# An attention FM kernel: two fills gathered from the given table, four gathers in flight, both copies of the joined table stored together

**Profile.** The page is one execution under the profiler, slowest core; times in us unless marked ns, Lnnn a source line. Parts: engine busy times, 40 slices in busy tenths (PEclk is TensorE's granted clock), DMA queues, the critical chain, the costliest instruction groups (busy, mean ns, idle before and its releaser), DMA issues.

```text
span 822.5 us, 26357 instructions
## 1 busy us (share of the span) xinstructions
PE 766.0 (93%) x10550; PEld 277.5 (34%) x10550; DVE 720.4 (88%) x1226; ACT 629.7 (77%) x674; POOL 547.5 (67%) x537
## 2 busy tenths in 40 slices
PE   0458998999999999999999999999999999999998
PEld 0123233333333333333333333333333333333332
DVE  3357889899999999999999999999999999999994
ACT  0246777788988878889888788888887888888785
POOL 5467667777776676667666766676667667766720
PEclk9979999999999999999999999999999999999999
DMA  7933251111111111111111111111111111111000
GB/s 235 249 53 25 23 24 29 27 26 23 25 22 23 20 24 23 23 23 24 22 22 19 26 22 22 24 23 22 23 20 24 23 22 25 22 22 22 12 0 2
DMA packets 20029, 27.57 MB, mean 34 GB/s; under 512 B 10026, under 2 KB 10148, under 8 KB 20004
## 3 DMA queue, kind: packets, MB, share of 16 engines
q0 software_dynamic: 16896, 17.07, 16.6%
q1 hardware_dynamic: 2165, 9.94, 3.2%
q10 hardware_dynamic: 942, 0.22, 0.1%
HBM read 20.59 MB, written 6.61 MB: 33 GB/s over the span
## 4 chain that ended last, share of the span: by engine, by line
PE 83%; DMA 9%; POOL 5%; issue 2%; ACT 0%; DVE 0%; ACTq 0%; POOLq 0%
PE Z L627 50%; PE SG L644 25%; DMA rows<-table,joint_idx 5%; POOL rows L328 5%; PE SG L658 4%; PE Z L589 4%; DMA rows<-in_L_rec_emb_v_dram,idx 4%; DMA idx_raw<-in_r_x_dram 0%; PE Z L722 0%; PE Z L701 0%; ACT y_sb L573 0%; ACTq L261 0%; DVE gram L369 0%; DVE idx L373 0%; DVE prod L371 0%
## 5 line engine op out<-in xcount | busy, mean ns | idle before, releaser
L481 DVE TENSOR_TENSOR X<-V 128x992 f32<-128x992 f32 (+15 forms) x1024 | 635.5, 692 | 31.1 <-ACT V L536 21.0
L328 POOL DMA_INDIRECT rows<-table,joint_idx x496 | 511.2, 1031 | 213.4 <-issue 136.6
L562 ACT ACTIVATE H<-Z,bias 128x992 f32<-128x992 f32 x512 | 515.8, 1094 | 107.4 <-PE Z L627 104.8
L627 PE MATMUL Z<-X,w_sb 64*64 64x496 f32 x4096 | 464.1, 587 | 6.2 <-DVE X L481 2.3
L627 PEld LDWEIGHTS Z<-X,w_sb 64*64 64x64 f32 x4096 | 145.8, 132 | 277.5 <-issue 273.8
L644 PE MATMUL SG<-H,score_w 128*32 128x496 f32 x2048 | 232.6, 583 | 0.0
L644 PEld LDWEIGHTS SG<-H,score_w 128*32 128x32 f32 x2048 | 56.8, 109 | 166.0 <-issue 92.7
L507 ACT ACTIVATE pV<-V,pmask 128x1024 f32<-128x1024 f32 x64 | 84.2, 1319 | 0.1
L451 DVE TENSOR_TENSOR prod<-SG,gram 128x496 f32<-128x496 f32 x32 | 21.6, 675 | 50.0 <-PE SG L644 50.0
L496 ACT COPY V<-Z 128x1024 f32<-128x1024 f32 x31 | 31.4, 1014 | 39.2 <-PE Z L589 39.2
L658 PEld LDWEIGHTS SG<-V,pV 128*32 128x32 f32 x4096 | 44.3, 109 | 24.8 <-issue 19.7
(11 more groups left out here) (50 smaller groups left out, 47.6 us busy)
## 6 DMA issues: line engine op xcount, KB each, us to landing
rows<-table,joint_idx POOLq DMA_INDIRECT x496, 3.9
table<-joined SPq DMA_DIRECT2D x8, 792.0 KB
H<-in_L_rec_emb_v_dram SPq DMA_DIRECT2D x4, 768.0 KB, 8.7
rows<-in_L_rec_emb_v_dram,idx POOLq DMA_INDIRECT x16, 7.7
w_all<-in_L_rec_w_dram,idx POOLq DMA_INDIRECT x16
idx_raw<-in_r_x_dram SPq DMA_DIRECT2D x2, 64.0 KB, 1.9
idx_raw<-in_r_x_dram ACTq DMA_DIRECT2D x2, 64.0 KB, 2.2
table<-tail SPq DMA_DIRECT2D x2, 54.7 KB
```

What stands on the lines that cost most here:

```text
L328: pool.indirect_dma_start(out=rows[t % 2][:, g * FILL_M + m, half, c0:c1], out_offset=None, in_=source, in_offset=bass.IndirectOffsetOnAxi ...
L481: last_one = nc.vector.tensor_tensor(xo, vj, vi, ALU.mult)
L562: nc.scalar.activation(H[:, s % H_SLOTS, :, COLS * g:COLS * g + COLS], Z[:, z_slot(t, r), :, 0:COLS], ACT.Relu, bias=bias[:, 0:1]).then_in ...
L627: done = nc.tensor.matmul(Z[64 * par:64 * par + 64, z_slot(t, r), half, 0:COLS], w_sb[k, :], X[k, s % X_SLOTS, par, GROUP * g:GROUP * g + ...
```

**Timings so far.**

| | before |
|---|---|
| time, median of 3 runs | 827.03 us (826.43 to 827.87) |
| profiled execution, its own time | 824.49 us |
| span of the profile | 822.5 us |
| PE / DVE / ACT / POOL busy | 93% / 88% / 77% / 67% |
| DMA packets | 20029, 27.57 MB |

**Computes.**

```python
# r_x (32, 2048) int32; emb_v (12500, 64); at_w (64, 64); at_b (64,); at_h, p (64, 1); w0 scalar; w1 (12500, 1)
V = emb_v[x]                                  # (32, 2048, 64)
iu, ju = np.triu_indices(32, k=1)             # 496 pairs of fields
VV = V[iu] * V[ju]
hid = jax.nn.relu(jnp.einsum('pbk,kh->pbh', VV, at_w) + at_b)
score = jnp.einsum('pbh,ho->pbo', hid, at_h)
pooled = jnp.sum(VV * score, axis=0)
logit = pooled @ p + w0 + jnp.sum(w1[x], axis=0)
return jax.nn.sigmoid(logit)
```

**Change tried.** Fill 1 is gathered from the given table as well (PLAIN_FILLS = 2), so its w1 values join those gathered one by one at the end: 32 gathers in place of 16. Both copies of the joined table are stored piece by piece together, without the wait between them, and GpSimd waits for all of them once, ahead of fill 2; rows are spread over both copies from there. Four gathers are in flight in place of three, in the first two fills, which are the ones still held. ScalarE joins the table, VectorE copies the first half fills from PSUM. The 212 rows behind the 128 runs are taken as 4 runs of 53 in place of 53 runs of 4, and the load of their w1 values is issued earlier. at_b, p and at_h are loaded as rows into one tile of 3 partitions, which TensorE transposes, in place of six loads with one element to a partition. TensorE does the gram products of fill 1 in its round 5, no longer at the end of fill 0.

```diff
-TAIL_RUN = 4
-PLAIN_FILLS = 1
+TAIL_RUN = 53
+PLAIN_FILLS = 2
 TAIL = (VOCAB - MAIN) // TAIL_RUN
-COPIES, SPREAD_FROM = 2, 4
+COPIES = 2
 GROUP_AFTER = (0, 3, 7, 10)
-LANES, IN_FLIGHT, HELD_FILLS = 4, 3, 4
+LANES, HELD_FILLS = 4, 2
...
         w_sb = sb("w_sb", [128, HID])
-        bias = sb("bias", [128, 1])
-        hcol = sb("hcol", [128, 1])
-        pcol = sb("pcol", [128, 1])
+        vectors = sb("vectors", [3, 128])
+        columns = sb("columns", [128, 3])
+        bias, pcol, hcol = [columns[:, n:n + 1] for n in range(3)]
...
 
         def store_piece(eng, n, k):
-            eng.dma_start(piece(copy(n), k), joined[:, k * PIECE:(k + 1) * PIECE, :]).then_inc(table_stored[n], 16)
+            eng.dma_start(piece(copy(n), k), joined[:, k * PIECE:(k + 1) * PIECE, :]).then_inc(table_stored, 16)
 
         def store_tail(eng, n):
-            eng.dma_start(last_rows(copy(n)), tail[:, :, :]).then_inc(table_stored[n], 16)
+            eng.dma_start(last_rows(copy(n)), tail[:, :, :]).then_inc(table_stored, 16)
...
             sp.dma_start(tail[:, :, 1:1 + EMB], last_rows(emb_v)).then_inc(tail_loaded, 16)
+            sp.dma_start(w0_sb[:, :], w0.to_broadcast([QUARTERS, 1])).then_inc(w0_loaded, 16)
             sp.wait_ge(w1_joined, 4)
             for k in range(PIECES):
                 sp.wait_ge(rows_joined[k], 1)
-                store_piece(sp, 0, k)
+                for n in range(COPIES):
+                    store_piece(sp, n, k)
             sp.wait_ge(tail_loaded, 16)
-            store_tail(sp, 0)
-            sp.wait_ge(table_stored[0], 16 * (PIECES + 1))
-            for k in range(PIECES):
-                store_piece(sp, 1, k)
-            store_tail(sp, 1)
+            for n in range(COPIES):
+                store_tail(sp, n)
...
                             n = GATHERS * t + 2 * (FILL_M * g + m) + half
-                            if held and n >= IN_FLIGHT:
-                                pool.wait_ge(rows_landed[(n - IN_FLIGHT) % LANES], 16 * ((n - IN_FLIGHT) // LANES + 1))
+                            if held and n >= LANES:
+                                pool.wait_ge(rows_landed[n % LANES], 16 * (n // LANES))
...
 
             pool.wait_ge(idx_ready, 1)
             gather(0)
-            pool.wait_ge(idx_ready, 4)
-            pool.wait_ge(table_stored[0], 16 * (PIECES + 1))
+            pool.wait_ge(idx_ready, 2)
             gather(1)
+            pool.wait_ge(spread_ready, 1)
+            pool.wait_ge(table_stored, 16 * COPIES * (PIECES + 1))
             pool.wait_ge(first_turned, 2)
             gather(2)
             for t in range(3, FILLS):
-                if t == SPREAD_FROM:
-                    pool.wait_ge(spread_ready, 1)
-                    pool.wait_ge(table_stored[1], 16 * (PIECES + 1))
                 pool.wait_ge(rows_turned, t - 2)
-                pool.wait_ge(w1_kept, 2 * (t - 1 - PLAIN_FILLS))
+                if t - 2 >= PLAIN_FILLS:
+                    pool.wait_ge(w1_kept, 2 * (t - 1 - PLAIN_FILLS))
                 gather(t, paced=True)
             for Q, n in plain_w1:
...
                                         ).then_inc(idx_ready, 1)
-
-
-            dve.wait_ge(w1_loaded, 32)
-            for c in (0, 1 + EMB):
-                nc.vector.tensor_copy(joined[:, :, c], raw_w1[:, :]).then_inc(w1_joined, 1)
-                nc.vector.tensor_copy(tail[:, :, c], tail_w1[:, :]).then_inc(w1_joined, 1)
-            for k in range(PIECES):
-                dve.wait_ge(raw_loaded[k], 16)
-                r0, r1 = k * PIECE, (k + 1) * PIECE
-                nc.vector.tensor_copy(joined[:, r0:r1, 1:1 + EMB], raw[:, r0:r1, :]).then_inc(rows_joined[k], 1)
+            dve.wait_ge(columns_ready, 1)
+            nc.vector.tensor_copy(columns[:, :], Z[:, 0, 0, 0:3]).then_inc(columns_kept, 1)
             nc.vector.memset(score_w[:, :, :], 0.0).then_inc(score_w_cleared, 1)
             nc.vector.memset(pick[:, :], 0.0).then_inc(mask_chain, 1)
             dve.wait_ge(iotas_ready, 1)
...
             dve.wait_ge(idx_ready, 4)
-            spread = joint_idx[:, :].rearrange("p (a m) -> p a m", m=NM)[:, :, SPREAD_FROM * FILL_M:NM]
+            spread = joint_idx[:, :].rearrange("p (a m) -> p a m", m=NM)[:, :, PLAIN_FILLS * FILL_M:NM]
...
-            last.then_inc(consts_ready, 1)
+            def loaded_consts():
+
+                dve.wait_ge(mask_chain, 6)
+                dve.wait_ge(columns_kept, 1)
+                for half in range(2):
+                    rng = slice(64 * half, 64 * half + 64)
+                    last = nc.vector.tensor_copy(pmask[rng, half:half + 1], pcol[rng, :])
+                last.then_inc(pmask_ready, 1)
+                dve.wait_ge(score_w_cleared, 1)
+                for half in range(2):
+                    rng = slice(64 * half, 64 * half + 64)
+                    own = slice(HALF_FIELDS * half, HALF_FIELDS * half + HALF_FIELDS)
+                    last = nc.vector.tensor_scalar(score_w[rng, :, own], own_step[rng, :, own], hcol[rng, 0:1], None, ALU.mult)
+                last.then_inc(consts_ready, 1)
+
+            def first_keep_v(g):
+
+                dve.wait_ge(first_turned, g + 1)
+                nc.vector.tensor_copy(V[0][:, g * GROUP:(g + 1) * GROUP, :], SG[1][:, :, :]).then_inc(first_v, 1)
...
                     dve.wait_ge(v_ready, t)
                 for r, (s, g) in enumerate(FIRST_ORDER if first else ORDER):
                     if first and r in (0, STEPS // 2):
+                        first_keep_v(g)
                         dve.wait_ge(first_v, g + 1)
+                    if first and r == 2:
+                        loaded_consts()
                     if r == 8:
...
                 load_idx(nc.scalar, q)
             nc.scalar.dma_start(raw_w1[:, :], w1[0:MAIN, :].rearrange("(p r) o -> p (r o)", p=128)).then_inc(w1_loaded, 16)
+            nc.scalar.dma_start(tail_w1[:, :], w1[MAIN:VOCAB, :].rearrange("(p r) o -> p (r o)", r=TAIL_RUN)).then_inc(w1_loaded, 16)
+            for n, vector in enumerate((at_b.rearrange("(o h) -> o h", o=1), p.rearrange("h o -> o h"), at_h.rearrange("h o -> o h"))):
+                for half in range(2):
+                    nc.scalar.dma_start(vectors[n:n + 1, half * 64:half * 64 + 64], vector).then_inc(vectors_loaded, 16)
             for half in range(2):
-                lo, hi = half * 64, half * 64 + 64
-                nc.scalar.dma_start(w_sb[lo:hi, :], at_w).then_inc(w_loaded, 16)
-            for half in range(2):
-                lo, hi = half * 64, half * 64 + 64
-                nc.scalar.dma_start(bias[lo:hi, :], at_b.rearrange("(h o) -> h o", o=1)).then_inc(bias_loaded, 16)
-                nc.scalar.dma_start(pcol[lo:hi, :], p).then_inc(p_loaded, 16)
-                nc.scalar.dma_start(hcol[lo:hi, :], at_h).then_inc(h_loaded, 16)
-            nc.scalar.dma_start(tail_w1[:, :], w1[MAIN:VOCAB, :].rearrange("(p r) o -> p (r o)", r=TAIL_RUN)).then_inc(w1_loaded, 16)
-            nc.scalar.dma_start(w0_sb[:, :], w0.to_broadcast([QUARTERS, 1])).then_inc(w0_loaded, 16)
+                nc.scalar.dma_start(w_sb[half * 64:half * 64 + 64, :], at_w).then_inc(w_loaded, 16)
             act.wait_ge(ident_ready, 1)
             nc.scalar.activation(warm[:, :], ident[0:QUARTERS, 0:1], ACT.Sigmoid).then_inc(sigmoid_loaded, 1)
 
-            def first_keep_v(g):
-
-                act.wait_ge(first_turned, g + 1)
-                nc.scalar.copy(V[0][:, g * GROUP:(g + 1) * GROUP, :], SG[1][:, :, :]).then_inc(first_v, 1)
-
-            first_keep_v(0)
-            act.wait_ge(bias_loaded, 32)
+            act.wait_ge(w1_loaded, 32)
+            for c in (0, 1 + EMB):
+                nc.scalar.copy(joined[:, :, c], raw_w1[:, :]).then_inc(w1_joined, 1)
+                nc.scalar.copy(tail[:, :, c], tail_w1[:, :]).then_inc(w1_joined, 1)
+            for k in range(PIECES):
+                act.wait_ge(raw_loaded[k], 16)
+                r0, r1 = k * PIECE, (k + 1) * PIECE
+                nc.scalar.copy(joined[:, r0:r1, 1:1 + EMB], raw[:, r0:r1, :]).then_inc(rows_joined[k], 1)
+            act.wait_ge(columns_kept, 1)
 
             def relus(t, parity, first, last):
                 for r in range(ROUNDS):
@@ -550,7 +547,6 @@
                         if r == (15 if late else 14):
                             keep_pv(t + 1, 1 - parity, 1)
                     if first and r == STEPS // 2:
-                        first_keep_v(1)
                         for half in range(2):
                             keep_pv(0, 0, half)
 
@@ -560,12 +556,11 @@
                     if g == 0 and (not first or s >= H_SLOTS):
                         act.wait_ge(scored, STEPS * t + s - H_SLOTS + 1)
                     nc.scalar.activation(H[:, s % H_SLOTS, :, COLS * g:COLS * g + COLS], Z[:, z_slot(t, r), :, 0:COLS], ACT.Relu,
-                                         bias=bias[:, 0:1]).then_inc(hid_ready, 1)
+                                         bias=bias).then_inc(hid_ready, 1)
...
```

(24 more changed lines are left out.)

**Estimate beforehand.** Up to the third fill the kernel was taken as bound by its gathers, not arithmetic. Fill 1 starting 6 to 7 us sooner, with nothing lost at the end, gave 827.0 - 6.5 = 820.5 us, between 815 and 825.5.

**Effect.** The edit saved 0.98% of the run time.

| | before | after |
|---|---|---|
| time, median of 6 runs | 826.73 us (825.93 to 829.78) | 819.10 us (818.36 to 819.95) |
| span of the profile | 822.5 us | 816.0 us |
| second half of fill 0 turned at | 47.54 us | 43.89 us |
| fill 1 turned at | 70.70 us | 67.17 us |
| fill 5 turned at | 163.54 us | 155.84 us |

The ratio is 0.9902, with a 95% interval of 0.9885 to 0.9919: the kernel became 7.6 us faster.

A forecast was written before the change was run, and what follows sets the result against it.

The forecast's parts named there:

- The second half of fill 0, 4 to 6 us earlier by a fourth gather in flight and by stores that end sooner: In the head: second half of fill 0 turned at 41 to 44 us in place of 47.5; stores end 3 to 5 us sooner.
- A fourth gather in flight takes away the waits on landings: In the head: 16 gathers, at 0.94 us plus 0.30 of issue each, need some 20 us where they took 22.5.
- Fill 1 starts 6 to 7 us sooner: Fill 1's start: 6 to 7 us sooner, last gather at about 60 us, held by fill 0's rounds and its gathers about alike.
- From fill 2 on a fixed chain: Behind the head: the rest is a fixed chain of TensorE work, so the head's gain goes straight to the end.
- The 16 more w1 gathers cost nothing: At the end: GpSimd's 16 more w1 gathers take 20 us, some 8 us remain before TensorE needs them, nothing is lost.
- The other side, stores crowding the first half: Fill 0: doubled stores crowd its gathers, first half turns some 5 us later, time 829 us; chance of slower 0.08.

The follow-up runs named there:

- late stores: The changed kernel with at_b, p and at_h loaded as columns again, the tail's w1 values behind them, without the transpose; 818.49 us, ratio 0.9943.

**Why the prediction was right, and where its reasons were not.**

The main cause of the gain is that GpSimd is no longer late with the gathers of the first fills. Two things made it late in the kernel before. VectorE's joins of the table held up its gathers: with only the joins moved to ScalarE the second half of fill 0 was turned (transposed by TensorE) at 43.3 us in place of 47.5. And fills 2 and 3 waited for landings before each gather: with only that changed the waits for rows at the turns of fills 1 to 4 fell from 5.25 to 0.75 us. With both edits and nothing else of the change, fill 5 was turned at 155.3 us against 163.5 before and 155.8 in the changed kernel, and the time was 817.9 us beside 823.3 for the kernel before on the same chip.

How the gain divides among the parts of the change isn't shown. Neither of the two edits was taken back in the changed kernel, and a fourth gather in flight, put alone into the kernel before, did nearly as much as both: fill 5 turned at 156.4 us and a time ratio of 0.9946, against 0.9948 for the two edits and 0.9902 for the whole change. The parts are remedies for the same lateness, and more than one of them is enough by itself.

**The time.** Forecast were 820.5 us, 815 to 825.5; measured 819.1 us, 7.6 us under before. The size was right, and so was where to look: GpSimd and the rows in the head. The steps were right only in part: of the forecast 6.5 us the head gave 3.5 up to fill 1, and fills 2 to 5, from which the forecast expected nothing, gave the rest. That the two made up the forecast size is luck.

**The second half of fill 0, 4 to 6 us earlier by a fourth gather in flight and by stores that end sooner.** It came 3.65 us earlier, and in the changed kernel neither reason was needed for it. The changed kernel with three gathers in flight had the turn at 43.2 us, with late stores at 43.7, with both of these and the copies apart at 45.0. In the kernel before a gather issued at 15.15 us kept GpSimd for 4.52 us in place of 0.94, until 0.12 us after VectorE's joins (16.00 to 19.55 us). That row stood in the timeline and the prediction passed it over, as it passed over that the change moves the joins to ScalarE. The Trainium skill, "SBUF — State Buffer", section "A bandwidth-pool intuition that's wrong (but worth ruling out)", describes this: a GpSimd DMA that meets a VectorE copy is blocked until the copy's end plus about 115 ns, since GpSimd can't write its descriptors. This trace agrees, with 0.12 us after the last of the four copies. The two other kernels with the joins on VectorE agree less well: with fills 2 and 3 not held one gather took 3.37 us and ended 0.81 us after the copies, and with four in flight two gathers took 1.45 and 1.26 us, the first of them ending while the copies still ran. The same page says in "Who interferes with whom" that ScalarE never waits on anyone; what the traces show is the other side, that the gathers didn't wait for ScalarE: during 5.6 us of joins on it they took 0.94 to 0.95 us.

**A fourth gather in flight takes away the waits on landings.** That holds in the kernel before: there it alone gave a turn of the second half at 41.7 us and a time ratio of 0.9946. In the changed kernel, where the joins are on ScalarE and fills 2 and 3 aren't held, taking it away cost nothing. Under the stores gathers and stores share the DMA engines: with three in flight the changed kernel moved 311 GB/s from 15 to 35 us and its stores were through by about 35 us, with four it moved 273 GB/s and the stores went on past 40 us. That the two effects cancel is the likely reading; no run separates them. Nor did the changed kernel's stores end 3 to 5 us sooner, as the forecast had it, though they were issued 7 us sooner (9.9 in place of 17.0 us): with one plain fill GpSimd waited for the last of them until 45.7 us, and the kernel before was down to 31 GB/s from 45 us on.

**Fill 1 starts 6 to 7 us sooner.** It was 3.5 us. The last gather of fill 1 did go out 5.2 us earlier (61.5 in place of 66.7 us), but it was then fill 0's own rounds that set the turn: the row shows a wait for a ReLU and none for rows. The prediction took the two as about even; the rounds (the 16 steps of products, ReLU and scores) take 23.3 us from the second half's turn to fill 1's in the kernel after and 23.2 before, so what fill 1 can gain is what the second half gains. The second plain fill itself was small: with one plain fill the gathers of fill 1 began at 45.7 us and the turn was 1.2 us later.

**From fill 2 on a fixed chain.** This was wrong, and it made good what the step before had promised too much. Before, the turns of fills 2, 3 and 4 waited 1.41, 0.94 and 2.01 us for rows. GpSimd was behind since the head, and a held fill spent 22.2 us (fill 1, where the forecast read 22.5) and 23.4 us (fill 2) on its 16 gathers; fill 2 of the changed kernel, not held, spent 20.4. After, none waited, and the lead grew from 3.5 to 7.7 us at fill 5.

**The 16 more w1 gathers cost nothing.** Right: the last ended at 801.2 us and TensorE needed them at 810.2, 9 us later; forecast were 8.

**The other side, stores crowding the first half.** It did not come: the first half was turned at 27.7 us in place of 30.6.

What stays open: single parts of the change undone left ratios of 0.9913 to 0.9943, timed in other sessions than the whole change with its 0.9902, so 1 to 3.4 us may hang on each by the ratios, while their traces show at most 2 us at fill 5 and their times (817.3 to 819.1 us) don't exceed the changed kernel's 819.1. And with the joins on ScalarE but fills 2 and 3 held, two gathers of 3.9 and 4.9 us in fills 2 and 3 ate the whole lead (fill 5 at 163.2 us) in the one trace there is. Each ended 0.82 us after a run of VectorE's products; what held them isn't known.

**What to carry to other kernels.**

Look in a timeline for the one instruction that takes several times its neighbours' time, above all a GpSimd gather beside a VectorE copy, and try such copies on ScalarE while GpSimd issues. Then time it: here that edit alone moved the turn by 4.3 us and the time by nothing clear (ratio 0.9975, 0.9950 to 1.0000), where releasing fills 2 and 3 as well gave 0.9948. A limit on transfers in flight that is needed under bulk traffic should end with it: behind it each wait is small (here 0.1 to 1.0 us beyond the usual 0.30), but a queue that is already late doesn't catch up while the limit lasts. And a lead in the head has to be followed turn by turn into the loop before it is counted, since waits further on can take it back or add to it. And when a part taken out costs nothing, it may still be a remedy that another part stands in for: put it alone into the kernel before as well.

**What was not expected of the hardware.**

- Gathers in flight that read one row can keep the DMA engines busy most of the time while they move little. Most indices are clamped to the last row, so one row of the given table is read nearly always, and of the joined table one row in each copy that is used. With four in flight the changed kernel, which reads fill 1 from the given table, shows a share of 0.62 at 23 GB/s from 45 to 50 us. The kernel before with four in flight, which reads fill 1 from the first copy of the joined table, shows 0.87 at 28 GB/s from 55 to 60 us, when its stores are through; the changed kernel with one plain fill, whose rows come from both copies, shows 0.10 at 16 GB/s from 45 to 50 us. The last two rows, in this order:

```profile
55.00:60.00 5.00, 4.81 (x47) 1.15 (x40) 5.00 (x9) 3.33 (x4) 3.40 (x4) 1.00 0.87 28
...
45.00:50.00 5.00, 2.77 (x17) 0.84 (x16) 4.83 (x8) 3.12 (x3) 3.42 (x4) 0.50 0.10 16
```

So it isn't the given table that makes the share high. The number in flight matters too: with three in flight and one copy the kernel before has 0.33 at 27 GB/s from 55 to 60 us, against the 0.87 with four. In the kernel before a gather of the joined table took 3.9 us to land (median) with three and 5.0 with four.
- More gathers in flight slowed the bulk stores beside them in the changed kernel: a mean of 273 in place of 311 GB/s from 15 to 35 us.
- The kernel before scatters more than the changed one (820.2 to 828.1 us over 28 runs, against 816.4 to 818.3 us over 7 of the changed kernel with three in flight, on the same chip). Why isn't known.
